# Four graph layers on one core: setup moved into the filling bodies, which are put in another order

## What was changed

`load_constants` goes. Its steps stand in the filling bodies: edge constants, masks and biases in the first, the splits of q, k, v and o and the sums of the recurrent weights in the second, the other splits and the attention bias in the third. x of group 0 is loaded first, x of group 1 ahead of the large weights, later groups one body earlier. The large weights come in two transfers. The raw weights lie in memory that the recurrent layer uses later. In filling body 3 (counted from 0) q, k and v of group 0 follow each other on PE at its start, k in other banks than q. The edge scores of `fresh` are taken out of their bank in the body that makes them, and the maximum stands ahead of `layer_out`. In the last two filling bodies the masks and exponentials of attention stand ahead of the work of the first layer.

```diff
+            load_x(sp, dram, k, 0, k.x_in[0])
+            sp.dma_start(raw[:, 0:2, :], weights[:, 0:2, :]).then_inc(gat_in, 16)
+            sp.dma_start(rows[:], dram["rows"]).then_inc(gat_in, 16)
...
+            load_x(sp, dram, k, 1, k.x_in[1])
+            sp.dma_start(raw[:, 2:10, :], weights[:, 2:10, :]).then_inc(front_in, 16)
+            sp.dma_start(raw[:, 10:RAW_SLOTS, :], weights[:, 10:RAW_SLOTS, :]).then_inc(weights_in, 16)
...
             def fill(now):                      # DVE
-                if now.fresh:
-                    fresh_stats(now.fresh)
-                if now.mid:
-                    edge_max(now.mid)
-                    edge_mask(now.mid)
                 if now.now:
                     mask(now.scored(0), 0)
                     mask(now.scored(0), 1)
+                if now.fresh:
+                    fresh_stats(now.fresh)
+                if now.setup == 0:
+                    edge_constants()
+                    mask_constants()
+                if now.mid:
+                    edge_mask(now.mid)
+                others(now, 0)
+                if now.now and now.now.from_group(1):
                     v_low(now.now)
-                others(now, 0)
-                if now.mid:
-                    wh_low(now.mid)
+                if now.setup == 3:
+                    project_low(now.front, "q", q_hi, q_lo, qT, k.bias_q)
+                    project_low(now.front, "k", k_hi, k_lo, kT, k.bias_k)
...
+                if now.mid:
+                    wh_low(now.mid)
+                if now.setup == 1:
+                    front_low()
+                if now.setup == 3:
+                    v_low(now.front)
...
+                if now.setup == 2:
+                    plain_low()
...
-                if now.norm:
-                    rows_low(att, now.norm, att_rows)
-                if now.mid:
-                    layer_out(now.mid)
                 renorm(now, 3)
                 if now.late:
                     moments(gru, now.late)
+                if now.norm:
+                    rows_low(att, now.norm, att_rows)
+                if now.fresh:
+                    edge_max(now.fresh)
+                if now.mid:
+                    layer_out(now.mid)
+                if now.setup == 2:
+                    attention_bias()
...
             def fill(now):                      # POOL
...
+                if now.setup == 1:
+                    pool.wait_ge(weights_in, 16)
+                    sum_weights()
...
+                if now.setup == 2:
+                    summed_low()
...
             def fill(now):                      # ACT
-                if now.mid:
-                    edge_leaky(now.mid)
...
+                if now.now:
+                    exponential(now.scored(0), 0)
+                    exponential(now.scored(0), 1)
+                    prob_high(now.scored(0))
                 if now.fresh:
                     fresh(now)
...
+                if now.setup == 1:
+                    front_high()
+                if now.setup == 2:
+                    plain_high()
...
+                if now.fresh:
+                    edge_leaky(now.fresh)
                 if now.mid:
                     layer_exp(now.mid)
...
                 if now.mid and i == 0:          # PE
                     transformed(now.mid)
+                if now.setup == 2 and i == 1:
+                    value_bias()
+                if now.setup == 3 and i == 0:
+                    pe.wait_ge(constants, 1)
+                    pe.wait_ge(att_hT_in, HT_DMAS)
+                    project(f, "q", q_ready)
+                    project(f, "k", k_ready)
+                    pe.wait_ge(q_lo, CHUNKS)
+                    project_v(f)
+                mix_and_close(now, i)
```

More of the change, by code:

```diff
@@ L74, in group, with load_x @@
     return bass.ds(g * GROUP, GROUP)
-def load_x(sp, dram, k, g):
+def load_x(sp, dram, k, g, landed):
     view = dram["x"].rearrange("b n d -> n b d")
[L80 to L216, removed]
@@ L219, in settle @@
+    sp.dma_start(k.x[:, group(g), :], view[:, group(g), :]).then_inc(landed, 16)
 def settle(eng, s):
@@ L318, in graph_layers @@
         gat, att, gru = Norm("gat"), Norm("att"), Norm("gru")
-        streams = [Stream(j) for j in range(2)]
         full = sb("full", [P, GROUP, FEATURES])
-        aT = sb("aT", [P, 2, CHUNKS, TOKENS], F16)
-        r = sb("r", [P, CHUNKS, TOKENS])
-        rh = sb("rh", [P, 2, CHUNKS, TOKENS], F16)
-        z = sb("z", [P, CHUNKS, TOKENS])
-        new = sb("new", [P, CHUNKS, TOKENS])
         att_rows = sb("att_rows", [P, 2, CHUNKS, GROUP, P], F16)
@@ L351, in graph_layers, with first @@
         gat_inv = sb("gat_inv", [P, GROUP])
+        with ExitStack() as early:
+            def first(name, shape, dt=F32):
+                return early.enter_context(nc.sbuf_tensor("setup_" + name, shape, dt))
+            raw = first("raw", [P, RAW_SLOTS, FEATURES])
+            cols = first("cols", [P, COL_SLOTS])
+            rows = first("rows", [P, 4, FEATURES])
+            adj = first("adj", [P, 2, NODES])
+            attn_vec = first("attn_vec", [P, 2, CHUNKS])
+            scratch = first("scratch", [P, 2, CHUNKS, FEATURES])
+            spread = first("spread", [P, 3, CHUNKS, P])
+            bv_split = first("bv_split", [P, 2, CHUNKS, P], F16)
+        streams = [Stream(j) for j in range(2)]
+        aT = sb("aT", [P, 2, CHUNKS, TOKENS], F16)
+        r = sb("r", [P, CHUNKS, TOKENS])
+        rh = sb("rh", [P, 2, CHUNKS, TOKENS], F16)
+        z = sb("z", [P, CHUNKS, TOKENS])
+        new = sb("new", [P, CHUNKS, TOKENS])
         a_ps = ps("a_ps", [P, CHUNKS, TOKENS])
@@ L358, in graph_layers, with front_of @@
         edge_ps = side_ps[:, 0, :].rearrange("p (b n) -> p b n", b=GROUP)
-        def front_of(at):
-            return a_ps if at.ahead_of(3) else side_ps[:, 2:4, :]
+        def front_of(at, name):
+            return a_ps if at.ahead_of(3) and not (name == "k" and at.ahead_of(1)) else side_ps[:, 2:4, :]
         def wide_of(at):
@@ L365, in wide_of @@
             return banks[:].rearrange("p c t -> p (c t)").rearrange("p (b f) -> p b f", b=GROUP)
+        crow = a_ps[:, 0, 0:FEATURES]
+        adj_in = sem("adj_in")
+        vectors_in = sem("vectors_in")
+        gat_in = sem("gat_in")
+        front_in = sem("front_in")
+        weights_in = sem("weights_in")
+        done = sem("setup_done")
+        gat_split = sem("gat_split")
+        front_hi = sem("front_hi")
+        front_lo = sem("front_lo")
+        plain_hi = sem("plain_hi")
+        plain_lo = sem("plain_lo")
+        summed_ready = sem("summed_ready")
+        summed_hi = sem("summed_hi")
+        summed_lo = sem("summed_lo")
+        bv_ready = sem("bv_ready")
+        crow_ready = sem("crow_ready")
+        biases = sem("biases")
+        constants = sem("constants")
+        FRONT = ("q", "k", "v", "o")
+        PLAIN = ("u3", "u5", "conv")
+        SUMMED = ("w4", "w5", "w3")
         a_ready = sem("gru_a_ready")
@@ L480, in __init__ @@
                 self.before = [step(g.shift(-1), 2), self.steps[0], self.steps[1]]
-                self.load = one(g.shift(7))
+                self.load = one(g.shift(8))
+                self.setup = g.index + 6 if isinstance(g.index, int) and g.index < 1 else None
                 self.fresh = one(g.shift(6))
@@ L557, in load @@
             def load(at):
-                sp.wait_ge(k.x_in, at.index * 16)
+                sp.wait_ge(k.x_in[at.parity], at.same * 16)
                 settle(sp, s)
-                load_x(sp, dram, k, at.index)
+                load_x(sp, dram, k, at.index, k.x_in[at.parity])
             def turn_prob(x):
@@ L630, in _, with step_of, split_of @@
         def _(dve):
+            n = [0]
+            def step_of(ins):
+                n[0] += 1
+                ins.then_inc(done, 1)
+                dve.wait_ge(done, n[0])
+            def split_of(hi, lo, full):
+                step_of(dve.tensor_copy(hi, full))
+                step_of(dve.tensor_tensor(lo, full, hi, ALU.subtract))
+            step_of(dve.memset(k.eps[:], LN_EPS))
+            step_of(dve.memset(k.minus_half[:], -0.5))
+            step_of(dve.memset(k.minus_one[:], -1.0))
@@ new lines, in edge_constants @@
+            def edge_constants():
+                dve.wait_ge(gat_in, 16 * 2)
+                for v in range(2):
+                    for c in range(CHUNKS):
+                        step_of(dve.tensor_tensor(scratch[:, v, c, :], raw[:, c, :], rows[:, ROWS["a1"] + v, :], ALU.mult))
+                        step_of(dve.reduce_sum(attn_vec[:, v, c:c + 1], scratch[:, v, c, :], AX))
+                        step_of(dve.tensor_copy(spread[:, v, c, :], attn_vec[:, v, c:c + 1].broadcast_to([P, P])))
+                        split_of(k.attn_vecs[:, HI, v, c, :], k.attn_vecs[:, LO, v, c, :], spread[:, v, c, :])
+                split_of(k.w[:, HI, 0:2, :], k.w[:, LO, 0:2, :], raw[:, 0:2, :])
```

(156 more changed lines are left out.)

25 lines of the change are left out of this document (13 added, 12 removed).

## What the kernel has to compute

```python
h = relu(layernorm(x)); x = x + graph_attention(h, W, a, beta, adj)      # edge scores, masked softmax, elu
h = relu(layernorm(x)); x = x + attention(h, Wq, Wk, Wv, Wo, mask=adj)   # 8 heads of 32
h = relu(layernorm(x))
for _ in range(3):                                                       # gated recurrent steps
    a = adj @ h                                                          # a_in = a_out
    z = sigmoid(w3(a, a) + u3(h)); r = sigmoid(w4(a, a) + u3(h))
    h = (1 - z) * h + z * tanh(w5(a, a) + u5(r * h))
x = x + h
h = relu(layernorm(x)); x = x + (adj @ h) @ weight + bias
```

## Where the time went without the edit

| | us |
|---|---|
| time, median of 3 runs (lowest to highest) | 1394.68 (1394.02 to 1395.04) |
| the profiled execution, its own time | 1389.01 |
| its span | 1387.2 |
| busy: PE / DVE / ACT / POOL | 1165.3 / 934.6 / 936.6 / 874.6 |
| mean granted TensorE clock | 0.956 |

### Its profile

How to read it: one execution, slowest core, us unless ns; L and a number is a source line. 1 busy time by engine, 2 the same in 40 slices (tenths; PEclk the granted TensorE clock), 3 DMA queues, 4 the chain that set the end, 5 groups by cost and what they waited for, 6 DMA issues and landing times. The chain is left out here.

```text
span 1387.2 us, 29776 instructions
## 1 busy us (share of the span) xinstructions
PE 1165.3 (84%) x10214; PEld 687.3 (50%) x10214; DVE 934.6 (67%) x2743; ACT 936.6 (68%) x1931; POOL 874.6 (63%) x843
## 2 busy tenths in 40 slices
PE   0346678699999999989999999998999999985676
PEld 0233444455555555555555555555555555442565
DVE  6356765668686768677777686868576665442897
ACT  1356777686868686868786868686777774542664
POOL 3233554677676767776868676767576675432685
PEclk9977779899999999999999999999999999997799
DMA  4223455444445545454545564443343252100123
GB/s 142 57 65 77 101 97 104 88 92 85 92 85 93 85 83 92 86 78 84 96 83 97 83 99 80 86 82 66 73 85 70 54 104 53 32 16 16 46 91 106
DMA packets 372609, 111.14 MB, mean 80 GB/s; under 512 B 352112, under 2 KB 372336, under 8 KB 372464
## 3 DMA queue, kind: packets, MB, share of 16 engines
q1 hardware_dynamic: 372464, 109.29, 41.2%
HBM read 12.79 MB, written 8.39 MB: 15 GB/s over the span
## 5 line engine op out<-in xcount | busy, mean ns | idle before, releaser
L61 PE MATMUL mid_gate_ps<-mid_aT,w_split 128*128 128x512 f16 x1152 | 259.4, 379 | 6.7 <-ACT mid_r L1157 6.7
L61 PEld LDWEIGHTS mid_gate_ps<-mid_aT,w_split 128*128 128x128 f16 x1152 | 109.2, 98 | 142.9 <-ACT mid_r L1157 14.8
L980 POOL TENSOR_TENSOR mid_prob<-mid_score,mid_prob 128x512 f16<-128x512 f32 x128 | 167.5, 1328 | 12.2 <-ACT mid_prob L1197 12.2
L941 POOL TENSOR_TENSOR mid_rh<-mid_r,mid_rh 128x512 f16<-128x512 f32 x96 | 109.6, 1162 | 97.6 <-ACT mid_rh L1163 97.6
L1188 ACT ACTIVATE mid_score<-mid_score,mid_row_min 128x128 f32<-128x128 f32 x512 | 160.4, 392 | 7.5 <-DVE mid_row_min L756 7.5
L930 POOL TENSOR_TENSOR mid_new<-mid_new,mid_h 128x512 f32<-128x512 f32 x96 | 121.3, 1281 | 68.7 <-ACT mid_new L1142 68.5
L756 DVE CUSTOM_DVE_ANT_0 mid_score<-mid_side_ps,mask_bias 128x128 f32<-128x128 f32 x512 | 113.8, 284 | 34.8 <-issue 17.9
L61 PE MATMUL mid_a_ps<-mid_aT,w_split 128*128 128x512 f16 x576 | 132.4, 379 | 3.8 <-DVE x_res L745 3.8
L61 PE MATMUL mid_a_ps<-mid_rh,w_split 128*128 128x512 f16 x576 | 132.3, 379 | 1.0 <-POOL mid_rh L941 0.8
L61 PE MATMUL mid_gate_ps<-mid_hT,w_split 128*128 128x512 f16 x576 | 132.9, 380 | 0.1
L935 POOL TENSOR_TENSOR mid_hT<-mid_h,mid_hT 128x512 f16<-128x512 f32 x64 | 72.7, 1157 | 88.3 <-ACT mid_hT L1152 88.3
(11 more groups left out here) (163 smaller groups left out, 2657.5 us busy)
## 6 DMA issues: line engine op xcount, KB each, us to landing
x_res<-in_x SPq DMA_DIRECT2D x16, 512.0 KB, 4.7
out<-x_res SPq DMA_DIRECT2D x16, 512.0 KB, 2.9
raw_weights<-in_weights SPq DMA_DIRECT2D x1, 3328.0 KB, 16.5
mid_probT<-mid_prob SPq DMA_TRANSPOSE x64, 4.5
mid_mixedT<-mid_mixed_split SPq DMA_TRANSPOSE x64, 2.8
rows<-in_rows SPq DMA_DIRECT2D x1, 512.0 KB, 4.1
mid_rows<-mid_hT SPq DMA_TRANSPOSE x32, 4.7
raw_weights<-in_weights SPq DMA_DIRECT2D x1, 256.0 KB, 2.8
```

Of the source, the lines that this page charges most:

```text
L61: last = pe.matmul(out, stationary(a, c), moving(b, c), start=start and c == 0 and n == 0, stop=stop and c == chunks - 1 and n == len(PART ...
L941: pool.tensor_tensor(rh[:, LO, c, :], r[:, c, :], rh[:, HI, c, :], ALU.subtract).then_inc(rh_lo, 1)
L980: pool.tensor_tensor(prob[x.parity][:, LO, heads(h), :], score[x.parity][:, heads(h), :], prob[x.parity][:, HI, heads(h), :], ALU.subtract ...
```

## Forecast, written ahead of the run

The prediction took the kernel, where the change acts, to be bound by latency, not an engine: no graph layers run before the setup ends. Its terms, -26 + 8 - 8 - 6 = -32 us, gave 1362 us, in 1344 to 1379.

## Timing with the edit

New time over old: 0.9911, so faster.

| | before | changed |
|---|---|---|
| time, median of 4 runs (lowest to highest), us | 1394.35 (1390.31 to 1395.04) | 1380.87 (1380.41 to 1382.40) |
| the profiled execution, its own time, us | 1389.01 | 1382.40 |
| its span, us | 1387.2 | 1380.6 |
| busy PE / DVE / ACT / POOL, us | 1165.3 / 934.6 / 936.6 / 874.6 | 1167.1 / 921.1 / 936.4 / 874.0 |

The ratio is 0.9911 with a 95% interval of 0.9890 to 0.9932: faster, by 7 to 11 parts in 1000. The profiled execution of before took less than any of its four timed ones, and that of the changed kernel is the slowest of its four: the medians lie 13.5 us apart and the two spans only 6.6. So a difference of a few us between two traces can be that of two executions. The time lies above the top of the forecast range, 1379.

What follows compares the result with a forecast made beforehand.

Steps and rivals of the forecast that it cites:

- That a gain in the filling reaches the end: From the first recurrent matmul, TensorE is busy 768 of 800 us and bodies nearly unchanged, so filling gains reach the end whole.
- 26 us for the earlier start: Setup and first group: first edge matmul at 25 to 26 us instead of 51.4, 26 us sooner.
- 8 us given back in three bodies: Filling bodies with splits: next statistics follow the edge matmuls, 3 us in each of three, +8 in all; splits mostly hide.
- 8 us for q, k and v at once: First group: TensorE's idle 9.8 us between q and k is taken away, of which 8 us count.
- The edge maximum priced for three bodies only: DVE's wait for the fresh group's edge scores was estimated at 3 us in each of three bodies with splits.
- 6 us won by attention ahead of the first layer: Two last filling bodies: attention ahead of the first layer may save some 3 us in each, 6 in all.
- The rival named for the other side: In-order queues delay the next group; six filling bodies give back 48 us against 38 won, ending at 1405; slower 0.04.

## Looking back

### Why the prediction was wrong

The main cause of the small gain: in the traces the change wins 24 us up to the first attention scores, and two of its own reorderings then lose 17 of them in the last two filling bodies and at the head of the opening one. With the edge scores taken out one body later and attention behind the first layer, as before, the kernel took 1363.5 us (0.9807 of the kernel before, on the same chip) and not 1380.9 (0.9911); by these ratios the two reorderings cost 14.5 us. Alone, the edge scores put back gave 1373.3 us and attention put back 1375.1. The forecast had no price for the first of the two in these bodies and counted the second as 6 us won. The steps of the forecast, one by one; the lead is how much earlier than in the kernel before the same matmul starts.

**That a gain in the filling reaches the end.** Right. From the first recurrent matmul to the end of the span, before, the changed kernel and the three with parts put back take 1168.3 to 1171.5 us.

**26 us for the earlier start.** Right in kind, 4 us too small: the first edge matmul moved from 51.39 to 21.06, 30.3 us. The forecast held the transpose of the first rows back behind the weights; it was issued at 16.08 and its matmul ran 5.0 us later, where before it took 4.7 (46.70 to 51.39).

**8 us given back in three bodies, 3 in each, as DVE waits for the edge scores ahead of the layer's end; the splits mostly hide.** The sum was near: the lead falls from 30.3 to 21.1 us between the edges of group 0 and of group 3. But it went in two bodies, 4.5 and 4.8 us, and only the second body's part was the edge maximum's: with it put back that body takes 17.2 us (20.96 to 38.15) where before took 17.8 and the changed kernel 22.4. The third takes 23.1 us with either arrangement, 18.3 before. What the timeline of all engines shows there, in the kernel with the edge scores put back:

```profile
33.62 4.61 POOL L926 TENSOR_TENSOR setup_raw<-setup_raw 128x512 f32<-128x512 f32 x3
...
34.07 6.38 DVE L594 TENSOR_TENSOR w_split<-setup_raw,w_split 128x512 f16<-128x512 f32 x4
34.83 2.74 PE L61 MATMUL mid_gate_ps<-mid_gat_wh,mid_gat_probT 128*128 128x256 f16 x12 [6.60 <-DMA mid_gat_probT<-mid_gat_prob]
...
40.37 0.67 DVE L662 TENSOR_REDUCE mid_gat_row_sum<-mid_gat_edge 128x4 f32<-128x512 f32 x1
...
41.53 1.66 DVE L681 SCALAR_TENSOR_TENSOR mid_gat_y<-mid_gate_ps,mid_gat_inv,mid_gat_y 128x256 f32<-128x256 f32 x4 [0.27 <-DVE mid_gat_inv L666]
```

The products for the layer's end are done at 37.6, but DVE is in its four splits until 40.4: 2.8 of the 4.8 us. No run took the splits out, so this share is read from the trace and not isolated.

**8 us for q, k and v at once.** Not shown. In the changed kernel the lead grows by 6.3 us, from 17.7 at q (95.87 against 78.18) to 24.0 at the first scores. But with the edge scores put back it is 24.0 at q and 24.3 at the scores, and with both parts put back 24.8 and 23.5, with q, k and v at once in both. What the scores wait for is DVE, which has to take the edge scores out of their bank. The changed kernel's row:

```profile
99.94 0.83 PE L1554 MATMUL mid_side_ps<-mid_kT,mid_qT 32*128 32x128 f16 x24 [4.37 <-DVE mid_gat_edge L646]
```

With the edge scores put back:

```profile
99.63 0.83 PE L1555 MATMUL mid_side_ps<-mid_kT,mid_qT 32*128 32x128 f16 x24 [10.09 <-DVE mid_gat_edge L646]
```

No run took q, k and v apart again. The terms without attention's, -26 + 8 - 8, add up to 26 us, and the kernel with both parts put back is 26.9 us faster by its ratio (1 - 0.9807, of 1394.35). That this fits is in part luck: its trace has 30.8 us won at the start, 3.9 given back by the edges of group 3, and nothing won behind q.

**The edge maximum priced for three bodies only.** This was the first step that failed. In those bodies it cost nothing in the end: the first scores start at 99.9 us with it and at 99.6 without, because in both kernels the bank that they wait for comes free at the same time. The forecast had no price for it in the last two and at the opening, where it costs 8.0 us with attention first (211.03 to 203.06) and 9.9 with attention second (203.77 to 193.84). In the changed kernel, by the timeline of all engines at the seam of the two last bodies:

```profile
132.94 2.72 PE L61 MATMUL mid_gate_ps<-mid_gat_wh,mid_gat_probT 128*128 128x256 f16 x12
...
138.77 0.60 ACT L1138 ACTIVATE mid_gat_edge<-mid_side_ps 128x512 f32<-128x512 f32 x1 [4.89 <-PE mid_side_ps L61]
139.40 0.69 DVE L646 TENSOR_TENSOR mid_gat_edge<-mid_gat_edge,mid_side_ps 128x512 f32<-128x512 f32 x1 [4.39 <-ACT mid_gat_edge L1138]
140.00 1.65 DVE L681 SCALAR_TENSOR_TENSOR mid_gat_y<-mid_gate_ps,mid_gat_inv,mid_gat_y 128x256 f32<-128x256 f32 x4
...
142.95 0.28 DVE L735 CUSTOM_DVE_ANT_0 mid_score<-mid_side_ps,mask_bias 128x128 f32<-128x128 f32 x1
...
146.46 2.44 ACT L1225 ACTIVATE mid_score<-mid_score,mid_row_min 128x128 f32<-128x128 f32 x8
```

DVE and ACT idle 4.4 and 4.9 us for the edge matmuls, and only then end the layer and come to the masks. The products that the layer's end needs were there at 135.7 us (the first row). With the edge scores put back, the layer's end runs during those matmuls, and the exponentials of the next group start at 141.64 and not at 146.46:

```profile
133.23 1.76 DVE L681 SCALAR_TENSOR_TENSOR mid_gat_y<-mid_gate_ps,mid_gat_inv,mid_gat_y 128x256 f32<-128x256 f32 x4
133.76 1.59 PE L61 MATMUL mid_side_ps<-mid_gat_hT,attn_vecs 128*128 128x512 f16 x6
...
139.07 0.69 DVE L646 TENSOR_TENSOR mid_gat_edge<-mid_gat_edge,mid_side_ps 128x512 f32<-128x512 f32 x1 [2.70 <-ACT mid_gat_edge L1139]
...
140.67 0.29 DVE L735 CUSTOM_DVE_ANT_0 mid_score<-mid_side_ps,mask_bias 128x128 f32<-128x128 f32 x1 [0.91 <-PE mid_side_ps L1555]
...
141.64 2.45 ACT L1226 ACTIVATE mid_score<-mid_score,mid_row_min 128x128 f32<-128x128 f32 x8 [1.28 <-DVE mid_row_min L735]
```

The opening pays again. In the changed kernel v of group 2 leaves PE at 192.6 us, but ACT rounds it behind the late end of the layer, and PE waits:

```profile
190.76 0.69 DVE L646 TENSOR_TENSOR mid_gat_edge<-mid_gat_edge,mid_side_ps 128x512 f32<-128x512 f32 x1 [2.93 <-ACT mid_gat_edge L1138]
...
195.51 1.06 ACT L1172 ACTIVATE mid_gat_y<-mid_gat_y 128x1024 f32<-128x1024 f32 x1
196.48 1.06 ACT L1219 CAST mid_v<-mid_a_ps 128x512 f16<-128x512 f32 x2
...
199.03 0.83 PE L1554 MATMUL mid_side_ps<-mid_kT,mid_qT 32*128 32x128 f16 x24 [6.43 <-DVE mid_v L772]
```

The same row of PE with both parts put back waits less than half as long, and the first recurrent matmul follows at 193.84 us and not at 211.03:

```profile
182.91 0.83 PE L1649 MATMUL mid_side_ps<-mid_kT,mid_qT 32*128 32x128 f16 x24 [2.95 <-DVE mid_v L772]
...
193.84 1.51 PE L61 MATMUL mid_a_ps<-adjT,mid_rows 128*128 128x128 f16 x24
```

All this turns on DVE, ACT and POOL taking their work in the written order. The Trainium skill says that the queues of these three are strict first in, first out (PSUM — Partial Sum Buffer, Engine vs sequencer instructions); the rows agree: of DVE's idle 4.39 us up to 139.40, the last 3.7 pass with the layer's products ready.

**6 us won by attention ahead of the first layer.** This step was wrong in sign. It costs 7.3 us beside the changed edge scores (first recurrent matmul at 211.03 us, and at 203.77 with attention put back) and 9.2 without them (203.06 and 193.84). The forecast took idle time of the engines for room and did not follow what stands behind what in a queue. In the changed kernel's last filling body:

```profile
150.40 0.83 PE L1554 MATMUL mid_side_ps<-mid_kT,mid_qT 32*128 32x128 f16 x24 [4.19 <-DVE mid_mixed L746]
...
155.70 1.06 ACT L1219 CAST mid_v<-mid_a_ps 128x512 f16<-128x512 f32 x2
...
156.31 1.29 DVE L772 TENSOR_TENSOR mid_v<-mid_a_ps,mid_v 128x512 f16<-128x512 f32 x2 [5.96 <-ACT mid_v L1219]
...
157.85 0.27 DVE L735 CUSTOM_DVE_ANT_0 mid_score<-mid_side_ps,mask_bias 128x128 f32<-128x128 f32 x1
...
159.67 0.86 PE L61 MATMUL mid_side_ps<-mid_v,mid_probT 128*128 128x33 f16 x24 [8.44 <-DVE mid_row_min L735]
```

The scores of the second graph are ready at 151.2. Their masks wait on DVE behind the low part of v, which waits for ACT, which has the first graph's exponentials, the norm, the edge exponentials and the splits before v. With v alone moved to the head of ACT's queue, the masks start at 151.98 and the first recurrent matmul comes 3.4 us sooner (3.9 with the edge scores put back too); the times, 1378.5 us for 1380.9 and 1372.1 for 1373.3, hardly show it. Even by the traces that is under half of what the new order costs. The rest stays open: another order of the transposes in the DMA queue brought 1.2 us in the trace and none in the time.

**The rival named for the other side,** that the in-order queues put the moved splits and the edge maximum in front of what the next group waits for, every filling body grows by 8 us or more and the kernel ends at 1405 us, had the mechanism of the loss in kind but not its place or size: the changed kernel's second and third bodies grew by 4.5 and 4.8 us, but its last one, to the next group's scores, by 12.8 (45.0 to 57.9). Its 38 us won are also not the sum of the forecast's own terms, 26 + 8 + 6 = 40, which gives 1403.

### What to carry to other kernels

Where engines take their work in the written order, a consumer moved up stands in front of everything behind it: before moving it, look up when its input is ready and what ready work it will hold back, in every body that has it, the last ones too. Undo the parts of a combined change one by one and together; here two of them gave back more than half of what the rest had won. The start of the steady stretch is the marker to watch: from it to the end of the span the kernel before, the changed one and the three with parts put back took the same within 3.2 us.

### What the runs showed of the hardware

A DVE instruction can last as long as the POOL instruction beside it. In the kernel with both parts put back, by the timeline of all engines:

```profile
138.57 0.29 DVE L654 CUSTOM_DVE_ANT_0 mid_gat_edge<-mid_gat_edge,mask 128x128 f32<-128x128 f32 x1 [0.21 <-DVE mid_gat_edge L646]
138.62 2.47 POOL L1011 TENSOR_TENSOR x_res<-x_res,mid_gat_y 128x1024 f32<-128x1024 f32 x1
...
138.79 2.44 DVE L654 CUSTOM_DVE_ANT_0 mid_gat_edge<-mid_gat_edge,mask 128x128 f32<-128x128 f32 x1
```

The same edge mask, both inputs in SBUF, takes 0.29 us and then 2.44, until POOL's 2.47 us are over. The Trainium skill describes an exclusive lock on ports that DVE and GpSimd share, held for the whole instruction by the one that starts first, when DVE reads two SBUF inputs and the GpSimd instruction reads SBUF too (SBUF — State Buffer, SBUF: two separate sides); these rows agree. The setup work shows the same: in the changed kernel the four splits on DVE beside POOL's sums took 6.38 us together, 1.36 to 1.75 each, where the same kind of split of 128x512 took 0.69 us at 16.56 us with POOL idle. The move did not bring this on: before, seven such splits beside POOL's work took 10.81 us, 1.54 each.

The transpose of the first rows, issued at 16.08 us while the 2304 KB of weights issued at 5.46 took 13.3 us to land, reached its matmul 5.0 us after its issue, against 4.7 on an idle queue before.
